# Rows in three long transfers a tile, other times for the own degrees, and 20 idle copies for 23

### What does this kernel compute?

```python
h = jnp.maximum(_layernorm(x, axis=-1), 0.0)      # x: 8192 x 256, adj: 8192 x 8192, float32
deg = adj.sum(axis=1)
dis = (deg + EPS) ** (-0.5)
a_norm = dis[:, None] * adj * dis[None, :]
x = x + (a_norm @ h) @ W.T + b                    # W: 256 x 256
```

### What was edited?

Rows are stored and loaded in thirds of a tile (2,816, 2,688 and 2,688 columns, runs of 11 and 10.5 KiB in a partition) in place of quarters of 2,048 columns (8 KiB), in three double slots for four. The last tile still ends in small transfers. The steps at which the chunks of the own quarters are brought, and with them the own degrees, are others; x tiles are asked for 0.1 step earlier, own products may follow their degrees 0.2 step earlier, and the evictions and the second reading of x are placed earlier. The idle cores make 20 copies in place of 23.

```diff
--- before.py
+++ after.py
@@ -12,7 +12,7 @@
 CORES = 8
 WORKERS = 4
-IDLE_PASSES = 23
+IDLE_PASSES = 20
 N = 8192
 FD = 256
 LN_EPS = 1e-5
@@ -33,19 +33,24 @@
-PIECE = 1024
-ROW_SLOTS = 8
+THIRDS = (2816, 2688, 2688)
+THIRD_FIRST = (0, 2816, 5504)
+PIECE = THIRDS[0] // 2
+ROW_SLOTS = 6
 LOADS, LOADS_OF, LOAD_STEP = [], [], []
 SUMMED = {"act": 0, "dve": 0}
 SUMS_END = []
 for _n in range(OTHERS):
-    _widths = [PIECE] * 8 if _n < OTHERS - 1 else [PIECE] * 6 + [PIECE // 2] * 2 + [PIECE // 4] * 4
+    _widths = [_w // 2 for _w in THIRDS for _ in range(2)]
+    if _n == OTHERS - 1:
+        _widths[4:] = [THIRDS[2] // 4] * 2 + [THIRDS[2] // 8] * 4
     LOADS_OF.append(range(len(LOADS), len(LOADS) + len(_widths)))
     for _i, _w in enumerate(_widths):
         _engine = ("act", "dve")[_i % 2]
         SUMMED[_engine] += 1
         LOADS.append((_n, sum(_widths[:_i]), _w, _engine, SUMMED[_engine]))
-        LOAD_STEP.append(_n + (_i + 1) / len(_widths))
+        LOAD_STEP.append(_n + (sum(_widths[:_i]) + _w) / N)
     SUMS_END.append(dict(SUMMED))
@@ -57,8 +62,8 @@
 LATE = 4
 LATE_FROM = OTHERS - LATE
-QUARTER_BEGINS = (6.4, 23.1, 32.1, 36.9)
-QUARTER_ENDS = (20.2, 30.1, 35.0, 38.2)
+QUARTER_BEGINS = (12.7, 20.2, 31.5, 36.9)
+QUARTER_ENDS = (23.8, 29.2, 34.8, 38.0)
 ON_TIME = 0.7
 CHUNKS = []
 for _a, _end in enumerate(QUARTER_ENDS):
@@ -76,7 +81,7 @@
         CHUNKS.append((_begin + (_end - _begin) * (_i + 1) / len(_ahead + _held), _kind, _p, _b))
 CHUNKS.sort()
 QUARTER_STEP = [max(step for step, _, _, of in CHUNKS if of == a) for a in range(QUARTERS)]
-TURN_LAG, POWER_LAG, SCALE_LAG, PRODUCT_LAG = 0.3, 0.4, 0.5, 0.7
+TURN_LAG, POWER_LAG, SCALE_LAG, PRODUCT_LAG = 0.3, 0.4, 0.5, 0.5
 UNITS = []
@@ -133,7 +138,7 @@
 GROUP_SLOTS = 4
 LATE_GROUPS = LATE // GROUP
 X_TILES = [range(n, n + GROUP) for n in [*range(LATE_FROM, OTHERS, GROUP), *range(0, LATE_FROM, GROUP)]]
-X_AHEAD = 2.7
+X_AHEAD = 2.8
 X_STEP = [X_TILES[i][0] - X_AHEAD for i in range(GROUPS)]
 STATS_STEP = [max(0, X_TILES[i][0] - X_AHEAD + 1.0) if i >= LATE_GROUPS else 0 for i in range(GROUPS)]
 NORM_STEP = [max(0, GROUP * (n // GROUP) - X_AHEAD + 1.7 + 0.2 * (n % GROUP)) for n in range(LATE_FROM)]
@@ -141,8 +146,8 @@
 OWN_X_STEP = [QUARTER_ENDS[0] - 4, QUARTER_ENDS[1] - 4, QUARTER_ENDS[1] + 0.8, QUARTER_ENDS[2] + 0.8]
 OWN_STATS_STEP = [step + 1.0 for step in OWN_X_STEP]
 OWN_NORM_STEP = [OWN_X_STEP[m // QUARTER_TILES] + 1.5 + 0.1 * (m % QUARTER_TILES) for m in range(OWN_TILES)]
-EVICT_STEP = [45.1 + 0.1 * i for i in range(QUARTERS)]
-BACK_STEP = [40.3 + 0.1 * i for i in range(QUARTERS)]
+EVICT_STEP = [44.8 + 0.1 * i for i in range(QUARTERS)]
+BACK_STEP = [38.8 + 0.1 * i for i in range(QUARTERS)]
 BIAS_STEP = 47.0
 LOAD_ORDER = sorted(
@@ -181,7 +186,7 @@
 def build_program():
     nc = bass.Bass("TRN2", target_bir_lowering=False)
-    rows = nc.dram_tensor("rows", [OTHERS, N // (2 * PIECE), T, 2 * PIECE], F32, kind="ExternalInput").ap()
+    rows = nc.dram_tensor("rows", [OTHERS, len(THIRDS), T, 2 * PIECE], F32, kind="ExternalInput").ap()
     turned = nc.dram_tensor("turned", [len(CHUNKS), T, 2, BANK], F32, kind="ExternalInput").ap()
     x_others = nc.dram_tensor("x_others", [GROUPS, T, GROUP, FD], F32, kind="ExternalInput").ap()
     x_own = nc.dram_tensor("x_own", [QUARTERS, T, QUARTER_TILES, FD], F32, kind="ExternalInput").ap()
@@ -330,7 +335,8 @@
                 if q >= ROW_SLOTS:
                     for before in LOADS[q - ROW_SLOTS:q - ROW_SLOTS + 2]:
                         sp.wait_ge(summed[before[3]], before[4])
-                source = rows[n, first // (2 * PIECE), :, first % (2 * PIECE):first % (2 * PIECE) + 2 * width]
+                third = max(i for i, at_column in enumerate(THIRD_FIRST) if at_column <= first)
+                source = rows[n, third, :, first - THIRD_FIRST[third]:first - THIRD_FIRST[third] + 2 * width]
                 s = q // 2 % (ROW_SLOTS // 2)
                 sp.dma_start(row_sb[:, 2 * s:2 * s + 2, :].rearrange("p s c -> p (s c)")[:, 0:2 * width], source
                              ).then_inc(row_loaded[s], 16)
@@ -717,7 +723,10 @@
         mine = turned_own[own].reshape(OWN_PAIRS, 2, T, QUARTERS, BANK)
         turned = np.stack([(others if kind == "other" else mine)[p, :, :, a].transpose(1, 0, 2)
                            for _, kind, p, a in CHUNKS])
-        rows = np.concatenate([adj[own0 + OWN:], adj[:own0]]).reshape(OTHERS, T, N // (2 * PIECE), 2 * PIECE).transpose(0, 2, 1, 3)
+        by_row = np.concatenate([adj[own0 + OWN:], adj[:own0]]).reshape(OTHERS, T, N)
+        rows = np.zeros((OTHERS, len(THIRDS), T, 2 * PIECE), np.float32)
+        for third, (first, width) in enumerate(zip(THIRD_FIRST, THIRDS)):
+            rows[:, third, :, :width] = by_row[:, :, first:first + width]
         x_tiles = np.concatenate([x[own0 + OWN:], x[:own0]]).reshape(OTHERS, T, FD)
         x_others = x_tiles[[n for tiles in X_TILES for n in tiles]].reshape(GROUPS, GROUP, T, FD).transpose(0, 2, 1, 3)
         x_own = x[own].reshape(QUARTERS, QUARTER_TILES, T, FD).transpose(0, 2, 1, 3)
```

### What does the profiler show before the change?

The page is one execution under the profiler, slowest core; times in us unless marked ns, Lnnn a source line. Parts: engine busy times, 40 slices in busy tenths (PEclk is TensorE's granted clock), DMA queues, the critical chain, the costliest instruction groups (busy, mean ns, idle before and its releaser), DMA issues.

```text
span 739.1 us, 119 instructions; the slowest of 8 cores (707.6 to 739.1 us)
## 1 busy us (share of the span) xinstructions
DVE 29.9 (4%) x1; ACT 692.9 (94%) x24; POOL 0.2 (0%) x4
## 2 busy tenths in 40 slices
DVE  2930000000000000000000000000000000000000
ACT  0069999999999999999999999999999999999999
POOL 0000000000000000000000000000000000000000
DMA  0000000000000000000000000000000000000000
GB/s 5 0 0 0 0 0 0 0 0 0 0 0 0 0 0 0 0 0 0 0 0 0 0 0 0 0 0 0 0 0 0 0 0 0 0 0 0 0 0 0
DMA packets 10, 0.10 MB, mean 0 GB/s; under 512 B 0, under 2 KB 0, under 8 KB 0
## 3 DMA queue, kind: packets, MB, share of 16 engines
HBM read 0.00 MB, written 0.00 MB: 0 GB/s over the span
## 4 chain that ended last, share of the span: by engine, by line
ACT 94%; DVEq 5%; issue 1%; ACTq 0%
ACT at L699 94%; DVEq L688 5%; DVEq L320 0%; ACT L699 0%; ACTq L698 0%
## 5 line engine op out<-in xcount | busy, mean ns | idle before, releaser
L699 ACT ACTIVATE at<-at 128x35840 f32<-128x35840 f32 x23 | 691.6, 30069 | 2.0
L699 ACT ACT_TABLE_LOAD x1 | 1.3, 1283 | 43.9 <-DVE at L693 43.9
L693 DVE MEMSET at<- 128x35840 f32 x1 | 29.9, 29925 | 13.9 <-issue 13.9
L182 POOL MEMSET const-bfloat16-1.0<- 128x1 bf16 x1 | 0.1, 102 | 0.0
L182 POOL MEMSET const-uint8-127<- 128x1 uint8 x1 | 0.1, 102 | 0.0
L182 POOL MEMSET const-float32-1.0<- 128x1 f32 x1 | 0.1, 99 | 0.0
L182 POOL MEMSET const-float32-0.0<- 128x1 f32 x1 | 0.1, 98 | 0.5 <-issue 0.5
```

The source lines that it names most:

```text
L182: nc = bass.Bass("TRN2", target_bir_lowering=False)
L693: nc.vector.memset(everything, 0.0).then_inc(fills_ready, 1)
L699: nc.scalar.activation(everything, everything, ACT.Copy).then_inc(fills_ready, 1)
```

### What were the times without the change?

| | us |
|---|---|
| median of 3 runs | 740.54 |
| the profiled execution, its time | 740.67 |
| the profiled execution, span of the slowest core (idle, core 2) | 739.1 |
| span of the idle cores | 738.7 to 739.1 |
| span of the working cores | 707.6 to 709.4 |
| core 3 (working): TensorE busy | 538.7 |
| core 3: VectorE / ScalarE / GpSimd busy | 362.2 / 252.5 / 386.3 |

### What happened to the run time?

The kernel now needs 4.4% less time.

The changed kernel takes 707.72 us (median of 4 runs, 706.74 to 709.22) where the kernel before took 740.75 us (740.35 to 741.18): a ratio of 0.9556, with a 95% interval of 0.9538 to 0.9574. That is 33.0 us less.

A forecast was written before the change was run, and what follows sets the result against it. With three idle copies fewer, the working cores, bound by transfers nearly to their end, set the time: 710.9 us, less 4 for packets and 3.5 for TensorE, is 703.4. Predicted: 703.5 us, 696 to 711 with 8 chances in 10.

The forecast's parts named there:

- the main term: Idle cores, three copies fewer: they drop from 739.1 to 648.9 us, so working cores set the end, at 710.9 us.
- the two small terms: On the working cores: 4 us saved by fewer, longer packets, and 3 to 4 us given back on TensorE by other quarter times.
- The idle cores set the end: Slowest idle core 739.1 us, slowest working core 709.4 us; with three copies fewer the kernel would take 710.9 us.
- Longer packets save 4 us: Row transfers of working cores: 6,144 packets fewer at about 11 ns each over 16 engines save 4 us.
- Three slots in place of four don't starve the transfers: Row slots hold 33 KiB for 32, so no starving; otherwise 397 GB/s and 743 us; slower had chance 0.02.
- TensorE is 12 us behind, and other quarter times give back 3 to 4 us: Late tiles' products on TensorE: some 12 us behind what its last 32 products need; other quarter times return 3 to 4 us.
- the first term: Fewer idle copies: with nothing else changed, working cores end the kernel at 709.4 + 1.5 = 710.9 us.

### Why was the prediction right?

I forecast 703.5 us, 696 to 711; measured were 707.72 us, 33.0 us less than before. The direction and the main term were right; the two small terms were together too large.

**The idle cores set the end.** This was the main step, and it is the main cause of the outcome. The kernel before with 20 idle copies in place of 23, and nothing else changed, took 711.25 us, against the 710.9 us forecast for this step. That is 29.5 of the 33.0 us. The changed kernel with its 23 copies put back took 741.3 us, the time of before (ratio 1.0004, 0.9995 to 1.0014). The idle cores went from 739 to 648 us in both uses of the number, and the working cores did not gain by it: 709.2 us in the mean of 5 runs with 20 copies, 709.4 us in the mean of 15 runs with 23.

**Longer packets save 4 us.** Right in what a packet costs, mis-sized in what reaches the end. With 20 idle copies and rows in thirds alone, all times as before, the kernel took 709.24 us, against 711.25 us: 2.0 us. At the 24th tile the rows led by 1.8 us, with 24 x 128 packets fewer, which is 1.8 us x 16 / 3,072 = 9 ns a packet (7 ns in the two other pairs of kernels with old rows and with thirds), near my 11 ns. At the 34th tile they led by 4.8 us, but some 2.8 us of that came from one place, 420 to 466 us, where core 3 moved 395 GB/s with the old rows and 420 with thirds.

What I took for granted was that time saved early is still there at the end. The last degree came at 685.9 us with thirds and at 685.8 us without. All transfers but 20 of x tiles go through one queue in order; a chunk whose slot is not free stops the rows behind it. At 504 to 518 us the queue stood still for 14 us with thirds, and had been let go only 2.7 us earlier than with the old rows, although it had got there 5.6 us earlier. The Trainium skill ("DMA: Bandwidth & Descriptors", section "Anatomy of one DMA — SWDGE (gpsimd) path") says that DMA engines don't wait on semaphores, and that the wait is on the issuing sequencer; the timeline, with no issue at all in those 14 us, agrees. What let it go was a product of the 34th tile, for which TensorE itself had been idle: the tile's degree was ready 4.9 us earlier with thirds, but GpSimd took its power only 2.4 us earlier, behind additions of chunks that stand before it in its list. What remains of the lead is 2 us at the end of the kernel, since TensorE got through more products while the rows led, and ended its main products 2.6 us earlier (657.5 us in the mean of the cores, against 660.1 us). That these orders take the whole lead was not shown by removing them.

The size also hangs on the other part of the change. With the new times in both, thirds took the kernel from 712.43 to 707.72 us, which is 4.7 us; the degree of the 44th tile then came 3.3 us earlier (643.8 us against 647.1 us), where with the old times it was 1.1 us.

**Three slots in place of four don't starve the transfers.** Right where it matters for the sign: the working cores ended at most at 706.5 us, far from the 739 us at which it would have turned out slower.

**TensorE is 12 us behind, and other quarter times give back 3 to 4 us.** Mis-sized, and by a wrong measure. The new times alone, with old rows and 20 idle copies, took 712.43 us, no gain at all (711.25 us without them, with overlapping runs). On top of the thirds they brought 1.5 us. And the 12 us were not a debt that earlier work can pay: with old rows, 20 idle copies and about half of the main products left out the kernel still took 707.76 us, only 3.5 us less. I had compared the end of the last products with the last late tile alone. But the late tiles' 27 us of products come behind the 18 us with W, which come behind the 44th tile, whose degree is there at 646 us, so most of these 12 us are in the order of the work. From the 44th tile's degree to the last main product it was 14.0 us with all products and 12.0 us with half. Of those 12.0 us some 1.7 us, an estimate, are the lower clock that TensorE was granted after idling (0.50 from 648 to 650 us on core 3, 1.2 GHz, against 1.00). So TensorE was some 4 us behind, not 12: on core 3, 9 product records of other tiles were still before it when the 44th was scaled, at 0.43 us each.

The two small terms came to 7.5 us in the forecast and to 3.5 us on the chip (711.25 to 707.72). With 0.35 us from the first term that is the 4.3 us by which the sum of 703.4 us was low. Neither of the two has a size of its own: thirds are worth 2.0 or 4.7 us and the new times 1.5 us or nothing, depending on which is put in first. The forecast added them up as if each stood alone, and that their sum was off by no more than 4 us is partly luck.

### What carries over to other kernels?

Look first at which core ends last: where one kind of core waits out the end of another, the gain of a change is bounded by the next core in line, and that core's span is already in the profile. A faster transfer shows first as a lead; compare the arrival of the same tile in both traces at several places, since a lead can be gone at the next wait of an in-order queue, or on an engine that takes its work in the order of a list, as GpSimd did here. Where a change has two parts, run each alone and compare both with the whole; here the sum of the two alone (2.0 us and -1.2 us) is not the 3.5 us of both. To see whether an engine that looks behind has time to give, count back from the last product through what must come in order, not only from its last input.

### What did the runs show of the hardware?

Working cores did not notice whether the idle cores were busy with copies in their last 60 us: 709.2 us without (mean of 5 runs, 707.5 to 710.4 us) and 709.4 us with them (15 runs, 707.5 to 711.3 us), and TensorE's mean granted clock between 0.861 and 0.891 in both.

In the slices 2 to 10 of core 3's span, transfers with rows in runs of 10.5 and 11 KiB moved 418 to 423 GB/s, where those with runs of 8 KiB moved 416 to 419, while the idle cores moved nothing.

With about half of the main products left out, TensorE's mean granted clock on the working cores fell from between 0.875 and 0.884 to between 0.751 and 0.763 (old rows, 20 idle copies, one profiled execution each), and the remaining products took longer each (the main products with x tiles 827 ns each on the page of core 3, against 683 ns with all products), which ate a part of what leaving them out saved.
